# A graph layer's edges in fewer gathered columns, and kernel points with their scalings on ScalarE

## The chip, the cores and the metric

The program runs on one core of a Trainium2 chip. A core has five engines that run side by side: TensorE (PE in the rows; PEld is its weight load), VectorE (DVE), ScalarE (ACT), GpSimd (POOL) and SyncE (SP). The metric is the device time of one execution in microseconds; lower is better.

## The reference

Two layers work on an image `x` of 2 x 256 x 64 x 64. Layer 0 adds a state-space block, layer 1 a 3x3 convolution in Winograd form. After each, a graph attention layer with a mixture of experts is added. The change touches the edges of both graph layers and the weights of the convolution.

The graph has M = 8192 nodes (2 x 4096 tokens) and an edge list of 1,048,576 pairs drawn from 0 to 65535. An index beyond the last node reads the last node, and a sum into a node beyond the last is dropped:

```
e = leaky_relu(a_src[src] + a_dst[dst]);  ee = exp(e - max over dst)
alpha = ee / sum of ee over dst
agg = segment_sum(h[src] * alpha, dst)          # 4 heads x 4 experts
scores = layernorm(agg + b_gat) ...; two of four experts per token
```

So an edge counts only when dst < M (one in eight). Where src < M too (a near edge, one in 64) its source row is needed; where src lies beyond (a far edge) the source is always the last node, and only the number of such edges per node is needed.

The convolution first turns each 3x3 kernel into 6x6 points: `wt = einsum('ti,ocij,uj->octu', G, weight, G) * (1 - mask)`, with G = [1/4 0 0; -1/6 -1/6 -1/6; -1/6 1/6 -1/6; 1/24 1/12 1/6; 1/24 -1/12 1/6; 0 0 1].

## The kernel before

`build` runs phases one after another, with a barrier of all engines between them: state-space block, graph layer g0 (`graph_experts`), kernel points, Winograd convolution, graph layer g1. Inside a phase each engine has its own instruction list in the order of the code, and semaphores (`wait_ge`, `then_inc`) tie them together.

**Edges** (`edges_phase`, once in each graph layer). A partition holds 8192 edges as two rows of keys: `near_key` and `far_key`. A key grows as dst falls, so the largest keys of a row are the edges that count. Near edges: an earlier phase has picked the 16 largest keys of each of 32 chunks (512 per partition). `take_near` sorts: 22 rounds of MAX8 (`dve.max`, the eight largest) and MATCH_REPLACE8 (`dve.match_replace`, which clears them) give 176 columns, one edge of each partition in each, in falling order. `decode` splits a key into source, target and the target's low and high part. GpSimd then issues two gathers per column (line 1345), one row of `g.table` and one of `g.dst_table` for each partition. The columns are worked off in 16 groups of 11 (`NG`). For a group VectorE waits for its gathers and forms the weights (`exponents`, line 1441; `values`). For each column ScalarE makes the one-hot of the target's low part (`low_of`, lines 1379 and 1383) and VectorE the one-hot of the high part times the values (`near_ones`, line 1463), and TensorE adds their product into PSUM (`near`, line 1581, four matmuls that show as eight). Since the columns are sorted, a column's targets lie in a band, and `window(q)` limits the matmul to it: 40 to 240 elements wide, 27,200 in all 176. Four buffers lie between the makers and TensorE.

Far edges: a far row has 32 chunks of 256 keys, two per group. `extract` takes 7 rounds of eight from a chunk (lines 1411 and 1416), so a group has 112 far columns. ScalarE and VectorE split them into two parts (`nodes`, `split_nodes`, `fields`), and `far_ones` (line 1435) makes 16 far columns at a time into two 16-bit one-hots: a far unit, seven per group. `far` (line 1590) multiplies them in 16 small matmuls. VectorE's order in a group: after each column's near one-hot comes one extraction round of the next group (columns 0 to 6) and one far unit (columns 4 to 10). If a last slot that should be empty is filled, or an edge lies outside its window (`outside`, once, in the last groups), `g.more` is set, and a fallback (`rest_passes`) repeats the work for what is left.

**Kernel points** (`kernel_points_phase`). For each of two halves `expand` is called twice, along one axis on passes of 768 elements and along the other on passes of 1536; each call is 12 VectorE operations, each waiting for the one before. Then six passes multiply by `1 - mask`, which ScalarE has made.

## Time and profile before

| what | us |
| --- | --- |
| median of 3 runs (5816.89 to 5819.93) | 5819.5 |
| profiled execution | 5815.38 |
| its span, first to last instruction | 5813.8 |
| VectorE, TensorE, GpSimd, ScalarE busy in the span | 4337.9, 4456.7, 3459.5, 2635.5 |
| edges stage of g0, from 2609 | 580 |
| edges stage of g1, from 4545 | 580 |
| kernel points, VectorE's first operation at 3886.71 | 73 |

The trace belongs to one execution and is a little shorter than the median. Busy times are those of the whole span; what a stage is worth has to be read from the stage. Starts are in microseconds from the span's start, a row's second number is its duration, and a group of instructions has its mean in nanoseconds. Near, far and group numbers start at zero.

### The profile page before, as it was taken

The page shows a single profiled execution, that of the slowest core. Times are in us where ns is not written, and L with a number is a line of the kernel's source. Part 1 is how long each engine was busy: PE and PEld are TensorE (multiplying, and loading weights), DVE is VectorE, ACT ScalarE, POOL GpSimd, SP SyncE. Part 2 cuts the span into 40 slices and gives each one's busy share as a digit, 9 for nine tenths or more (in the row PEclk, how much of TensorE's full clock was granted, in tenths as well). Part 3 has the DMA queues.
Part 4 walks back from the last instruction along what each step waited for, and adds up shares of the span by engine and source line. Part 5 has one row for each costly group of instructions (what it writes and reads, how often), then busy time and mean ns, then how long its engine had stood idle before and what let it go on. Part 6 is the DMA issues. An engine that isn't in the chain of part 4 may idle for free. (4 is left out here: it accounts for less than half of the span.)

```text
span 5813.8 us, 62896 instructions
## 1 busy us (share of the span) xinstructions
PE 4456.7 (77%) x18614; PEld 2850.8 (49%) x18614; DVE 4337.9 (75%) x7043; ACT 2635.5 (45%) x4207; POOL 3459.5 (60%) x2267
## 2 busy tenths in 40 slices
PE   5788888888888888755767799935657377669997
PEld 2233333333333333335767688833544366658885
DVE  5988888888888889589877534456987988763444
ACT  5566666666666665354444232313316244423221
POOL 4888888888888889407885244420000588713444
PEclk7788888888888888886886899967878589769998
DMA  1111111111111111171000134441216300012444
GB/s 52 40 40 40 40 40 37 40 40 40 40 40 40 40 40 37 57 153 29 5 5 4 57 98 129 129 163 60 80 44 181 41 5 5 5 36 80 128 130 136
DMA packets 225608, 350.19 MB, mean 60 GB/s; under 512 B 80640, under 2 KB 130816, under 8 KB 222992
## 3 DMA queue, kind: packets, MB, share of 16 engines
q1 hardware_dynamic: 168976, 235.25, 13.8%
q0 software_dynamic: 56320, 111.36, 7.6%
q8 instruction: 124, 2.03, 0.2%
q14 instruction: 188, 1.54, 0.1%
HBM read 254.22 MB, written 92.27 MB: 60 GB/s over the span
## 5 line engine op out<-in xcount | busy, mean ns | idle before, releaser
L676 DVE TENSOR_TENSOR_SCAN mamba_hb<-mamba_dA,mamba_state,mamba_bank 128x512 f32<-128x512 f32 x1024 | 1255.0, 1267 | 71.4 <-ACT mamba_dA L560 17.0
L1581 PE MATMUL g_edges_near_sum<-g_edges_rhs,g_edges_lo 128*128 128x200 f32 (+10 forms) x2816 | 596.6, 373 | 261.9 <-DVE g_edges_rhs L1463 155.8
L258 POOL TENSOR_TENSOR mamba_hc_hi<-mamba_hb,mamba_c_ring 128x1024 f32<-128x1024 f32 x256 | 603.0, 2356 | 253.8 <-DVE mamba_hb L676 253.8
L672 DVE TENSOR_TENSOR mamba_bank<-mamba_dtu,mamba_bank 128x1024 f32<-128x1024 f32 x512 | 628.3, 1227 | 102.1 <-POOL mamba_dtu L243 30.9
L1581 PEld LDWEIGHTS g_edges_near_sum<-g_edges_rhs,g_edges_lo 128*128 128x128 f32 x2816 | 526.3, 244 | 285.2 <-issue 157.1
L560 ACT ACTIVATE mamba_dA<-mamba_dt,mamba_a_neg 128x512 f32<-128x512 f32 x1024 | 654.8, 711 | 4.1 <-POOL mamba_dt L238 3.0
L1751 POOL DMA_INDIRECT g_experts_xg<-g_rows,g_experts_ids x304 | 308.4, 1015 | 563.1 <-PE g_experts_bank L1808 437.5
L376 PE MATMUL mamba_bank<-mamba_hc_lo,mamba_ident 128*128 128x512 f32 x1024 | 588.6, 703 | 58.8 <-POOL mamba_hc_lo L254 58.8
L262 POOL TENSOR_TENSOR mamba_y_hi<-mamba_y_hi,mamba_hc_hi 128x1024 f32<-128x1024 f32 x256 | 601.6, 2350 | 20.2
L254 POOL TENSOR_TENSOR mamba_hc_lo<-mamba_hb,mamba_c_ring 128x1024 f32<-128x1024 f32 x256 | 602.1, 2352 | 4.0 <-DVE mamba_hb L676 4.0
L1819 PE MATMUL g_experts_bank<-g_experts_xs,g_experts_w 128*128 128x256 f32 x2432 | 555.0, 382 | 0.0
L1830 PE MATMUL g_experts_bank<-g_experts_w,g_experts_hid 128*128 128x256 f32 x2432 | 549.7, 379 | 0.0
L1345 POOL DMA_INDIRECT g_edges_rows_g<-g_table,g_edges_ends x352 | 464.9, 1321 | 119.5 <-issue 106.7
L2071 DVE TENSOR_TENSOR g_experts_yo<-g_experts_bank,g_experts_b 128x512 f32<-128x512 f32 x152 | 105.0, 691 | 564.2 <-PE g_experts_bank L1830 564.2
L1830 PEld LDWEIGHTS g_experts_bank<-g_experts_w,g_experts_hid 128*128 128x128 f32 x2432 | 462.2, 190 | 62.5
L1819 PEld LDWEIGHTS g_experts_bank<-g_experts_xs,g_experts_w 128*128 128x128 f32 x2432 | 454.1, 192 | 56.2
L1345 POOL DMA_INDIRECT g_edges_dst_g<-g_dst_table,g_edges_ends x352 | 386.8, 1099 | 107.3 <-issue 107.3
L362 PE MATMUL mamba_bank<-mamba_prj,mamba_ident 48*128 48x512 f32 x512 | 321.6, 711 | 132.7 <-DVE mamba_bank L672 132.7
L376 PEld LDWEIGHTS mamba_bank<-mamba_hc_lo,mamba_ident 128*128 128x128 f32 x1024 | 201.6, 217 | 433.9 <-issue 318.8
L1886 ACT ACTIVATE g_experts_hid<-g_experts_bank,g_experts_b 128x256 f32<-128x256 f32 x608 | 254.8, 470 | 317.5 <-PE g_experts_bank L1819 317.5
L1763 POOL DMA_INDIRECT g_experts_yg<-g_slots,g_experts_local_i x256 | 243.2, 950 | 227.5 <-DVE g_experts_acc L2079 145.2
L398 PE MATMUL mamba_bank<-mamba_y,mamba_w 128*128 128x512 f32 x512 | 269.4, 675 | 102.3 <-ACT mamba_u L518 90.2
(383 smaller groups left out, 7733.9 us busy)
## 6 DMA issues: line engine op xcount, KB each, us to landing
mamba_c_ring<-mamba_c_rows SPq DMA_DIRECT2D x128, 512.0 KB, 3.6
g_slots<-g_experts_yo SPq DMA_DIRECT2D x152, 256.0 KB, 2.1
g_features_xt<-x SPq DMA_DIRECT2D x32, 512.0 KB, 4.1
g_features_ends<-in_L_ffn_edge_index SPq DMA_DIRECT2D x32, 512.0 KB, 3.7
g_rows<-g_features_by_token POOLq DMA_DIRECT2D x32, 512.0 KB, 4.0
g_experts_xt<-x SPq DMA_DIRECT2D x32, 512.0 KB, 5.1
kernels_mask<-in_L_conv_mask SPq DMA_DIRECT2D x12, 768.0 KB, 8.5
mamba_xt<-in_x SPq DMA_DIRECT2D x16, 512.0 KB, 3.7
```

The costliest lines, as they stand in the source:

```text
L254: pool.tensor_tensor(hc_lo[:, n % 2], hb[:, n % 2, 0:HM], c, ALU.mult).then_inc(hlo_s, 1)
L258: pool.tensor_tensor(hc_hi[:], hb[:, n % 2, HM:MB], c, ALU.mult).then_inc(hhi_s, 1)
L262: pool.tensor_tensor(y_hi[:, b], y_hi[:, b], hc_hi[:], ALU.add).then_inc(yadd_s, 1)
L362: pe.matmul(bank[:, B_BANK + n % 2], ident[0:RW, k:k + 1].to_broadcast([RW, P]), prj[:, b], start=True, stop=True).then_inc(b_s, 1)
L376: mm = pe.matmul(bank[:, Y_BANK + m], ident[:], hc_lo[:, n % 2, m], start=False, stop=n == NS - 1)
L560: act.activation(dA[:, n % 2, m], dt[:, b, m], ACT.Exp, scale=a_neg[:, m, n:n + 1]).then_inc(dA_s, 1)
L672: dve.tensor_tensor(bank[:, DBU:DBU + HM], dtu[:, b, HM * h:HM * h + HM], bcast(bank[:, B_BANK + n % 2], HM), ALU.mult).then_inc(dbu_s, 1)
L676: dve.tensor_tensor_scan(out=hb[:, n % 2, m], data0=dA[:, n % 2, m], data1=bank[:, DBU + m % 2], initial=state[:, b, n, m:m + 1], op0=ALU. ...
L1345: pool.indirect_dma_start(out=out[:, q], out_offset=None, in_=table, in_offset=bass.IndirectOffsetOnAxis(ap=ends[:, e, q:q + 1].bitcast(U3 ...
L1581: mm = pe.matmul(near_sum[:, j, h0 * TW:h1 * TW], lo[:, q % BUFS, j * P:(j + 1) * P], rhs[:, q % BUFS, h0:h1].rearrange("p n c -> p (n c)" ...
L1819: mm = pe.matmul(bank[:, at, (f % 2) * SLOT:(f % 2 + 1) * SLOT], w_1[:, t % WB, kb, f * P:(f + 1) * P], xs[:, t % 2, kb], start=kb == 0, s ...
L1830: mm = pe.matmul(bank[:, DOWN + t % 2, u * C:(u + 1) * C], hid[:, t % 2, f, u * P:(u + 1) * P], w_2[:, t % WB, f], start=f == 0, stop=f == ...
```

## The change

Near edges: the sorting still takes 22 rounds. The first 18 give 144 columns as before; the other four go to a tile `tail` of 32 per partition. SP writes the tail to DRAM and reads it back so that one row holds the tails of 16 partitions (8 rows of 512). Eight more rounds on these rows take the 64 largest of each (`take_merged`, at column 5), and SP carries the 512 keys back as four columns over all partitions (144 to 147), decoded at column 30, whose window is the whole 320 elements. 148 columns stand in groups of 10; the last two groups have four columns each.

Far edges: five rounds per chunk instead of seven. What a chunk holds beyond 40 is picked from long rows, two halves of 4096 keys, two rounds each (`take_extra`); they are a seventeenth group of 32 far columns. The 82 units (16 x 5 + 2) are spread evenly over the first 140 columns (`units_at`), each with one extraction round of the next group ahead of it; the long rounds follow units 35, 37, 75 and 77, which stand at columns 61, 64, 129 and 133. The far fields are split at the last unit of each group. `outside` comes at column 140.

Kernel points: ScalarE does the scalings (by -1/6, 1/12, 1/6, 1/4) and the copy; VectorE keeps two sums and four additions per call.

```diff
-FAR_CHUNK, FAR_ROUNDS = EC // 32, 7
+FAR_CHUNK, FAR_ROUNDS = EC // 32, 5
...
-NEAR_ROUNDS = 22
-NEAR_COLS = 8 * NEAR_ROUNDS
+
+NEAR_ROUNDS, TAIL_ROUNDS = 18, 4
+NEAR_DIRECT, TAIL = 8 * NEAR_ROUNDS, 8 * TAIL_ROUNDS
+MERGE, MERGE_ROUNDS = 16, 8
+MERGED, BLOCKS = 8 * MERGE_ROUNDS, P // MERGE
+NEAR_COLS = NEAR_DIRECT + BLOCKS * MERGED // P
...
+NEAR_GROUP = 10
+NEAR_GROUPS = [(a, min(a + NEAR_GROUP, NEAR_DIRECT)) for a in range(0, NEAR_DIRECT, NEAR_GROUP)] + [(NEAR_DIRECT, NEAR_COLS)]
...
-NEAR_GROUP, FAR_GROUP = NEAR_COLS // GROUPS, FAR_COLS // GROUPS
+FAR_GROUP = FAR_COLS // GROUPS
...
+HALVES, HALF_ROUNDS = 2, 2
+HALF_SLOTS = 8 * HALF_ROUNDS
+EXTRA_SUBS = HALVES * HALF_SLOTS // FAR_SUB
...
-KEPT = PICKS + NEAR_COLS
+KEPT = PICKS + NEAR_COLS + MERGE * TAIL
...
+        UNITS = GROUPS * FAR_SUBS + EXTRA_SUBS
+
+        def units_at(q):
+            return range(q * UNITS // (NEAR_DIRECT - 4), (q + 1) * UNITS // (NEAR_DIRECT - 4)) if q < NEAR_DIRECT - 4 else ()
...
+            if q >= NEAR_DIRECT:
+                return 0, NHI
...
+                sp.wait_ge(near_max, NEAR_ROUNDS + TAIL_ROUNDS)
+                sp.dma_start(tail_d, tail[:]).then_inc(tail_out, 16)
+                sp.wait_ge(tail_out, 16)
+                sp.wait_ge(no_keys, 1)
+                sp.dma_start(to_merge, tail_d.rearrange("(b m) c -> b (m c)", m=MERGE)).then_inc(tail_in, 16)
+                sp.wait_ge(merge_max, MERGE_ROUNDS)
+                sp.dma_start(merged_d.rearrange("(b m) -> b m", m=MERGED), merged[:]).then_inc(merged_out, 16)
+                sp.wait_ge(merged_out, 16)
+                sp.dma_start(near_taken[:, 0, NEAR_DIRECT:NEAR_COLS], merged_d.rearrange("(p c) -> p c", p=P)).then_inc(merged_in, 16)
...
+                    if k < GROUPS:
+                        act.wait_ge(far_cleared, CHUNKS * FAR_ROUNDS * (k + 1))
+                        taken = far_taken[:, k * CHUNKS:(k + 1) * CHUNKS, :].rearrange("p c s -> p (c s)")
+                    else:
+                        act.wait_ge(extra_max, HALVES * HALF_ROUNDS)
+                        taken = far_extra[:].rearrange("p h s -> p (h s)")
...
+                for q in range(NEAR_COLS):
+                    if q == NEAR_DIRECT:
+                        act.wait_ge(ff_s, 2 * len(PARTS))
+                    low_of(q)
+                    for unit in units_at(q):
+                        k, j = divmod(unit, FAR_SUBS)
+                        if j == FAR_SUBS - 1 and k < GROUPS:
+                            nodes(k + 1)
+                            fields(k + 1)
+                    if q == NG:
+                        act.wait_ge(own_s, 5)
+                        act.activation(g.logits[:, 0:2], g.logits[:, 0:2], ACT.Exp).then_inc(own_exp, 1)
+                    k = group_of(q)
+                    if q == NEAR_GROUPS[k][1] - 1 and q + 1 < NEAR_COLS:
+                        weights(k + 1)
...
                 def decode(part):
-                    a, b = (8 * r for r in PARTS[part])
-                    here = slice(a, b)
-                    dve.wait_ge(near_max, PARTS[part][1])
+                    here = slice(*PARTS[part])
+                    if part < 2:
+                        dve.wait_ge(near_max, PARTS[part][1] // 8)
+                    else:
+                        dve.wait_ge(merged_in, 16)
...
-                def take_near(part):
-                    for r in range(*PARTS[part]):
+                def take_near(rounds):
+                    for r in rounds:
                         if r:
                             dve.wait_ge(near_cleared, r)
-                        dve.max(near_taken[:, 0, 8 * r:8 * r + 8], near_key[:, EC:EC + PICKS]).then_inc(near_max, 1)
+                        out = near_taken[:, 0, 8 * r:8 * r + 8] if r < NEAR_ROUNDS else tail[:, 8 * (r - NEAR_ROUNDS):8 * (r - NEAR_ROUNDS) + 8]
+                        dve.max(out, near_key[:, EC:EC + PICKS]).then_inc(near_max, 1)
                         dve.wait_ge(near_max, r + 1)
-                        dve.match_replace(near_key[:, EC:EC + PICKS], near_taken[:, 0, 8 * r:8 * r + 8], near_key[:, EC:EC + PICKS], 0.0).then_inc(near_cleared, 1)
+                        dve.match_replace(near_key[:, EC:EC + PICKS], out, near_key[:, EC:EC + PICKS], 0.0).then_inc(near_cleared, 1)
+
+                def take_merged():
+                    dve.wait_ge(tail_in, 16)
+                    for r in range(MERGE_ROUNDS):
+                        out = merged[:, 8 * r:8 * r + 8]
+                        if r:
+                            dve.wait_ge(merge_cleared, r)
+                        dve.max(out, to_merge).then_inc(merge_max, 1)
+                        dve.wait_ge(merge_max, r + 1)
+                        dve.match_replace(to_merge, out, to_merge, 0.0).then_inc(merge_cleared, 1)
+
+                def take_extra(h, r):
+                    n = h * HALF_ROUNDS + r
+                    keys, out = far_key[:, h * (EC // HALVES):(h + 1) * (EC // HALVES)], far_extra[:, h, 8 * r:8 * r + 8]
+                    dve.wait_ge(far_cleared, CHUNKS * FAR_ROUNDS * (h + 1) * (GROUPS // HALVES))
+                    if r:
+                        dve.wait_ge(extra_cleared, n)
+                    dve.max(out, keys).then_inc(extra_max, 1)
+                    dve.wait_ge(extra_max, n + 1)
+                    dve.match_replace(keys, out, keys, 0.0).then_inc(extra_cleared, 1)
...
                     dve.wait_ge(side_s, n_sides)
-                    dve.wait_ge(ff_s, 4)
+                    dve.wait_ge(ff_s, 6)
...
-                    dve.tensor_tensor(near_key[:, EC + PICKS:EC + KEPT], near_keys, below[:], ALU.mult).then_inc(back_s, 1)
+                    dve.tensor_tensor(near_key[:, EC + PICKS:EC + PICKS + NEAR_COLS], near_keys, below[:], ALU.mult).then_inc(back_s, 1)
                     dve.wait_ge(back_s, 4)
+                    dve.wait_ge(merge_cleared, MERGE_ROUNDS)
                     dve.tensor_reduce(full[:, 2:3], near_key[:, EC + PICKS:EC + KEPT], AX.X, ALU.max).then_inc(full_s, 1)
...
+                dve.memset(near_key[:, EC + PICKS:EC + KEPT], 0.0).then_inc(no_keys, 1)
                 dve.tensor_reduce(full[:, 0:1], picks[:, :, 8 * PICK_ROUNDS - 1], AX.X, ALU.max).then_inc(full_s, 1)
...
-                for part in range(len(PARTS)):
-                    take_near(part)
-                    decode(part)
-                dve.tensor_copy(full[:, 1:2], near_taken[:, 0, NEAR_COLS - 1:NEAR_COLS]).then_inc(full_s, 1)
-                dve.wait_ge(ff_s, 2 * len(PARTS))
-                dve.wait_ge(near_cleared, NEAR_ROUNDS)
+                take_near(range(0, 3))
+                decode(0)
+                take_near(range(3, NEAR_ROUNDS))
+                decode(1)
+                take_near(range(NEAR_ROUNDS, NEAR_ROUNDS + TAIL_ROUNDS))
+                dve.wait_ge(no_keys, 1)
+                dve.wait_ge(near_max, NEAR_ROUNDS + TAIL_ROUNDS)
+                dve.tensor_copy(full[:, 1:2], tail[:, TAIL - 1:TAIL]).then_inc(full_s, 1)
+                dve.wait_ge(ff_s, 4)
+                dve.wait_ge(near_cleared, NEAR_ROUNDS + TAIL_ROUNDS)
...
-                for k in range(GROUPS):
-                    more = k + 1 < GROUPS
-                    for c in range(NG):
-                        near_ones(k * NG + c)
-                        if more and c < FAR_ROUNDS:
-                            extract(k + 1, c)
-                        if far_at(c) >= 0:
-                            far_ones(k, far_at(c))
-                        if k == 0 and c == 9:
-                            own_logits()
-                        if k == GROUPS - 2 and c == 9:
-                            outside()
-                        if more and c == 8:
+                for q in range(NEAR_COLS):
+                    near_ones(q)
+                    for unit in units_at(q):
+                        k, j = divmod(unit, FAR_SUBS)
+                        if k + 1 < GROUPS:
+                            extract(k + 1, j)
+                        far_ones(k, j)
+                        for h in range(HALVES):
+                            first = ((h + 1) * GROUPS // HALVES - 1) * FAR_SUBS
+                            if unit in (first, first + 2):
+                                take_extra(h, (unit - first) // 2)
+                        if j == FAR_SUBS - 1 and k < GROUPS:
+                            split_nodes(k + 1)
+                    if q == 5:
+                        take_merged()
+                    if q == NG - 1:
+                        own_logits()
+                    if q == 3 * NG:
+                        decode(2)
+                    if q == NEAR_DIRECT - 4:
+                        outside()
+                    k = group_of(q)
+                    a, b = NEAR_GROUPS[k]
+                    if b < NEAR_COLS:
+                        if q == max(a, b - 2):
                             exponents(k + 1)
-                        if more and c == NG - 1:
-                            split_nodes(k + 1)
+                        if q == b - 1:
                             values(k + 1)
-                dve.tensor_reduce(full[:, 3:4], far_taken[:, :, slots - 1], AX.X, ALU.max).then_inc(full_s, 1)
+                dve.wait_ge(extra_max, HALVES * HALF_ROUNDS)
+                dve.tensor_reduce(full[:, 3:4], far_extra[:, :, HALF_SLOTS - 1], AX.X, ALU.max).then_inc(full_s, 1)
...
-                for k in range(GROUPS):
-                    for c in range(NG):
-                        near(k * NG + c)
-                        if far_at(c) >= 0:
-                            far(k * FAR_SUBS + far_at(c))
+                for q in range(NEAR_COLS):
+                    near(q)
+                    for unit in units_at(q):
+                        far(unit)
...
             def _(act):
+                def scale_inputs(q):
+                    (w0, w1, w2), n = stage(q)
+                    if q:
+                        act.wait_ge(made, 4 * q)
+                        act.wait_ge(ends_s, 2 * q)
+                    act.activation(parts[:, 0, 0:n], w1, ACT.Copy, scale=-1.0 / 6).then_inc(parts_s, 1)
+                    act.activation(parts[:, 1, 0:n], w1, ACT.Copy, scale=1.0 / 12).then_inc(parts_s, 1)
+
+                def scale_sums(q):
+                    (w0, w1, w2), n = stage(q)
+                    for k, f in enumerate((-1.0 / 6, 1.0 / 6)):
+                        act.wait_ge(summed, 2 * q + k + 1)
+                        act.activation(sums[:, k, 0:n], sums[:, k, 0:n], ACT.Copy, scale=f).then_inc(scaled, 1)
+
+                def ends_of(q):
+                    (w0, w1, w2), n = stage(q)
+                    act.activation(out_of(q, 0), w0, ACT.Copy, scale=0.25).then_inc(ends_s, 1)
+                    act.copy(out_of(q, 5), w2).then_inc(ends_s, 1)
...
                 act.wait_ge(one_s, 1)
-                for kb, t in chunks:
-                    act.wait_ge(mask_in[t], 16 * kb + 16)
-                    act.activation(mask[:, t], mask[:, t], ACT.Identity, scale=-1.0, bias=one[:]).then_inc(kept, 1)
+                act.wait_ge(loaded, 16 * KB)
+                for kb in range(KB):
+                    for q in (2 * kb, 2 * kb + 1):
+                        scale_inputs(q)
+                        scale_sums(q)
+                        ends_of(q)
+                    keep(kb)
...
-                def expand(w0, w1, w2, out, n):
-
...
+                def expand(q):
+                    (w0, w1, w2), n = stage(q)
+                    if q:
+                        dve.wait_ge(made, 4 * q)
+                        dve.wait_ge(ends_s, 2 * q)
+                    dve.tensor_tensor(sums[:, 0, 0:n], w0, w2, ALU.add).then_inc(summed, 1)
+                    dve.scalar_tensor_tensor(out=sums[:, 1, 0:n], in0=w0, scalar=0.25, in1=w2, op0=ALU.mult, op1=ALU.add).then_inc(summed, 1)
+                    for k in range(2):
+                        dve.wait_ge(parts_s, 2 * q + k + 1)
+                        dve.wait_ge(scaled, 2 * q + k + 1)
+                        dve.tensor_tensor(out_of(q, 2 * k + 1), sums[:, k, 0:n], parts[:, k, 0:n], ALU.add).then_inc(made, 1)
+                        dve.tensor_tensor(out_of(q, 2 * k + 2), sums[:, k, 0:n], parts[:, k, 0:n], ALU.subtract).then_inc(made, 1)
+
+                def apply_mask(kb):
+                    dve.wait_ge(made, 8 * (kb + 1))
+                    dve.wait_ge(ends_s, 4 * (kb + 1))
                     for t in range(TILE_IN):
                         n = kb * TILE_IN + t
                         dve.wait_ge(kept, n + 1)
                         dve.tensor_tensor(points[:, kb, :, t], points[:, kb, :, t], mask[:, t], ALU.mult).then_inc(masked, 1)
+
+                dve.wait_ge(loaded, 16 * KB)
+                for kb in range(KB):
+                    expand(2 * kb)
+                    expand(2 * kb + 1)
+                    apply_mask(kb)
                 dve.wait_ge(masked, KB * TILE_IN)
```

## Rows read from the trace of the kernel before

**Rows 1.** Stretches: length; PE, PEld, DVE, ACT, POOL busy (instructions); clock; DMA.
```profile
2609.00:3190.00 581.00, 403.00 (x3212) 374.99 (x3212) 474.58 (x1305) 250.28 (x401) 427.84 (x385) 0.76 0.10 13
4545.00:5125.00 580.00, 401.47 (x3212) 373.49 (x3212) 474.42 (x1305) 250.28 (x401) 427.33 (x385) 0.77 0.10 13
```

**Rows 2.** Waits of VectorE, first edges stage: total us, times, longest.
```profile
DVE g_edges_logit L1441 <- DMA g_edges_dst_g<-g_dst_table,g_edges_ends: 78.1, 14, 6.1
DVE g_edges_val L1454 <- ACT g_edges_val L1373: 9.1, 16, 0.6
```

**Rows 3.** Timeline of GpSimd: gathers 1, 23, 155, 177 and 352.
```profile
2616.48 1.03 POOL L1345 DMA_INDIRECT g_edges_rows_g<-g_table,g_edges_ends  x1 [6.40 <-DVE g_edges_hi_i L1476]
...
2644.08 0.94 POOL L1345 DMA_INDIRECT g_edges_rows_g<-g_table,g_edges_ends  x1 [0.30 <-issue]
...
2810.83 0.94 POOL L1345 DMA_INDIRECT g_edges_rows_g<-g_table,g_edges_ends  x1 [0.30 <-issue]
...
2845.24 0.94 POOL L1345 DMA_INDIRECT g_edges_rows_g<-g_table,g_edges_ends  x1 [0.30 <-issue]
...
3148.60 0.94 POOL L1345 DMA_INDIRECT g_edges_dst_g<-g_dst_table,g_edges_ends  x1 [0.30 <-issue]
```

**Rows 4.** Timeline of VectorE in the first group, columns 5 and 6.
```profile
2669.22 0.75 DVE L1411 MAX8 g_edges_far_taken<-g_far_key 128x8 f32<-128x256 f32 x2
...
2670.67 1.22 DVE L1435 TENSOR_TENSOR g_edges_far_lo<-g_edges_iota_wide,g_edges_field_b 128x2048 bf16<-128x2048 bf16 x1
...
2672.40 0.30 DVE L1463 SCALAR_TENSOR_TENSOR g_edges_rhs<-g_edges_iota_f,g_edges_hi_f,g_edges_val 128x80 f32<-128x80 f32 x1
```

**Rows 5.** Groups of VectorE's picks by shape, first edges stage: busy us, mean ns.
```profile
L1416 DVE MATCH_REPLACE8 g_far_key<-g_edges_far_taken,g_far_key 128x256 f32<-128x256 f32 x224 | 89.7, 407 | 0.0
L1411 DVE MAX8 g_edges_far_taken<-g_far_key 128x8 f32<-128x256 f32 x224 | 83.4, 413 | 0.0
...
L1485 DVE MAX8 g_edges_near_taken<-g_near_key 128x8 f32<-128x512 f32 x22 | 15.3, 694 | 0.7
L1487 DVE MATCH_REPLACE8 g_near_key<-g_edges_near_taken,g_near_key 128x512 f32<-128x512 f32 x22 | 14.9, 675 | 0.0
```

**Rows 6.** Timeline of TensorE, mid stage and towards its end.
```profile
2963.76 1.46 PE L1581 MATMUL g_edges_near_sum<-g_edges_rhs,g_edges_lo 128*128 128x180 f32 x8 [0.30 <-DVE g_edges_rhs L1463]
...
2985.40 2.74 PE L1581 MATMUL g_edges_near_sum<-g_edges_rhs,g_edges_lo 128*128 128x180 f32 x8 [5.38 <-DVE g_edges_rhs L1463]
2987.93 1.17 PE L1590 MATMUL g_edges_far_sum<-g_edges_far_hi,g_edges_far_lo 128*128 128x64 bf16 x16
...
3102.42 2.00 PE L1581 MATMUL g_edges_near_sum<-g_edges_rhs,g_edges_lo 128*128 128x100 f32 x8
```

**Rows 7.** Stretches of 20 us; granted clock is the third number from the end.
```profile
3020.00:3040.00 20.00, 15.32 (x133) 13.92 (x133) 19.38 (x62) 11.30 (x19) 16.04 (x14) 0.91 0.09 5
...
3160.00:3180.00 20.00, 20.00 (x153) 20.00 (x152) 12.15 (x19) 12.86 (x20) 0.00 (x0) 0.50 0.00 1
```

**Rows 8.** Timeline of the stage's end.
```profile
3150.93 0.20 DVE L1441 TENSOR_TENSOR g_edges_logit<-g_edges_rows_g,g_edges_dst_g 128x44 f32<-128x44 f32 x1 [5.95 <-DMA g_edges_dst_g<-g_dst_table,g_edges_ends]
...
3185.36 1.25 PE L1599 MATMUL g_edges_near_sum<-g_edges_zero_b 128*128 128x320 bf16 x4
...
3188.55 0.14 DVE L1565 TENSOR_SCALAR g_more<-g_edges_full 1x1 int32<-1x1 f32 x1
```

**Rows 9.** Timeline of VectorE in kernel points, first and last operations.
```profile
3886.71 0.56 DVE L2185 TENSOR_SCALAR kernels_half<-kernels_k 128x768 f32<-128x768 f32 x1 [13.80 <-DMA kernels_k<-in_L_conv_weight]
...
3949.21 10.10 DVE L2203 TENSOR_TENSOR points<-points,kernels_mask 128x1536 f32<-128x1536 f32 x6
```

**Rows 10.** Groups by shape in kernel points.
```profile
L2170 ACT ACTIVATE kernels_mask<-kernels_mask,kernels_one 128x1536 f32<-128x1536 f32 x12 | 18.9, 1575 | 94.5 <-DMA kernels_mask<-in_L_conv_mask 94.5
...
L2189 DVE TENSOR_TENSOR kernels_s<-kernels_s,kernels_half 128x1536 f32<-128x1536 f32 x4 | 7.0, 1757 | 0.1
...
L2189 DVE TENSOR_TENSOR kernels_s<-kernels_s,kernels_k 128x768 f32<-128x768 f32 x4 | 3.8, 958 | 0.1
```

117 lines of the change are left out of this document (54 added, 63 removed).

## The prediction

> **What bounds the kernel now.** I read the stretches first, to find the changed work, then the waits of VectorE inside it, then the timelines of GpSimd, VectorE and TensorE. The change touches two kinds of stage. The edges stage runs twice; the first lasts from 2609 to 3188.7 us and VectorE is busy for 475 us of it, GpSimd for 428 [rows 1, 8]. The second has the same edge list and the same program, so I cost one and double it. The kernel-points stage runs once.
>
> In the edges stage VectorE's largest wait is for gathered rows: 78.1 us in 14 waits, 5.6 each, at line 1441 [rows 2]. So GpSimd, which issues two gathers per column, sets the pace. It issued 352 gathers from 2616.48 to 3149.54. Undisturbed, 22 gathers took 27.60 us (2616.48 to 2644.08), or 1.2545 each; in a steady group they took 34.41 us (2810.83 to 2845.24) [rows 3]. The steady group holds seven far units (a far unit is the pair of 16-bit compares at line 1435), so a unit costs GpSimd 6.81/7 = 0.97 us. Over the stage it is less: 533.1 - 352 x 1.2545 = 91.5 us for 112 units, 0.82 each. I take 0.9. Beside VectorE's picks (MAX8, MATCH_REPLACE8) alone, as before 2644, gathers are undisturbed.
>
> VectorE's own time in a steady group is 34.4 - 5.6 = 28.8 us for 11 columns; that holds its short wait for ScalarE's exponential, 9.1 us in 16 groups [rows 2], which stays. A far unit takes 1.73 us (2670.67 to 2672.40), one extraction round of two far chunks 1.45 (2669.22 to 2670.67), a near one-hot about 0.3 [rows 4].
>
> **The gathers.** 148 columns instead of 176: 56 gathers less, 56 x 1.2545 = 70 us. Far units fall from 112 to 82 (16 groups of 5, and 2): 30 x 0.9 = 27 us. GpSimd's last gather is then issued near 2616.5 + 296 x 1.2545 + 80 x 0.9 = 3060. Before, the last group's rows arrived at 3150.9, 1.4 us after the last issue [rows 3, 8]. So GpSimd by itself gives 90 us.
>
> **VectorE in a group.** Ten columns hold 82/140 x 10 = 5.86 units: 28.8 - 1.14 x (1.73 + 1.45) - 0.3 = 24.9 us. GpSimd needs 25.1 + 5.86 x 0.9 = 30.4 us for ten. GpSimd still sets the pace, with 5.5 us to spare per group.
>
> **What is added to VectorE.** The merge is 8 rounds on rows of 512: 0.69 + 0.09 + 0.68 us and issue [rows 5], 1.5 a round, 12 us, at column 5. Four long picks work on rows of 4096, which no row shows. From 256 to 512 elements MAX8 rises from 413 to 694 ns and MATCH_REPLACE8 from 407 to 675 [rows 5]; carried on, 4.63 + 4.43 + 0.09 = 9.15 us a pick. The lower bound is nothing added per element beyond the row of 512 (1.4 us a pick), the upper sixteen rows of 256 (13.1 us); the straight line lies between and I take it: 18.3 us a pair. At the bounds a pair is 15 us less or 8 us more. The clearing of the spare columns and the third decode are eight operations, none longer than the row of 512 (0.69): between nothing and 5.5 us; most are 4 wide, so I take 2. The moved logits of the own edges and the group's small operations stay.
>
> VectorE is at column 5 at 2669 [rows 4]; to column 128 its work is 123 x 2.49 + 12 + 18.3 + 5 = 342, so 3011. GpSimd delivers columns 130 to 139 at 2616.5 + 280 x 1.2545 + 74 x 0.9 + 1.4 = 3036. So the merge and the first pair (columns 61 and 64) are hidden under the gathers, with 25 us to spare; without that cover they would cost 30.
>
> **The end.** The second pair stands at columns 129 and 133, and nothing hides it. From 3036 VectorE does one unit with extraction (3.2), three more units (5.2), six one-hots (1.8) and the pair (18.3): 3064. By then GpSimd is done, so the last gathers are no longer waited for; TensorE is late next. While a pick runs TensorE is idle 9 us; then ten near columns, four far units of 1.17 us and the four merged columns over all 320 columns are left. A near column 180 wide took 1.46 us, or 2.74 just after an idle stretch; one of 100 took 2.00 at the low rate [rows 6]. The granted clock was 0.91 in mid stage and 0.50 near the end [rows 7], that is between the two levels and at the lower. At the high one the rest is 10 x 1.05 + 4.7 + 4 x 2.6 = 26 us, at the low one 20 + 4.7 + 4 x 4.9 = 44. I take 36: low at first, higher in the wide columns. VectorE needs 46 - 28 = 18 us for the same columns (the 46 being eight units, an extraction round, 20 one-hots, two groups' small operations of 3.2 each, and the pair), beside it. The close, from the zeroing matmuls to the last flag, stays 3.3 us [rows 8]. The stage ends at 3064 + 36 + 3.3 = 3103, 85 us earlier. Twice: 170.
>
> The Trainium skill ("TensorE: Matmul & The Clock Gate", What's actually happening) says that the reduced clock is the default and that activity releases it. By that the idle picks could leave all of the tail at the low rate, and the sum would be 8 us worse per stage. The 2.74 us row after an idle stretch agrees with it, and the mean clock of 0.91 with such stretches in it speaks for a quick return.
>
> **The queues.** SP issues four small DMAs behind the weight loads; its only other work there is a wait for those loads. VectorE's 22 rounds of 1.5 us end near 2645, and it asks for the first result at column 5 (2669); a gather lands 1.4 us after its issue [rows 3, 8], so two hops fit in 24 us even at several times that. The merged columns are asked for at column 30 and their gathers are the last eight on GpSimd; behind them stand only the memsets that the outside test at column 140 needs, after 3064 in any case. On ScalarE the far fields now follow their unit at once, and its one-hots of the next column queue behind that wait; it is busy 250 us for 176 columns [rows 1], 1.42 a column against 2.5 on VectorE, and four buffers lie between, so it catches up; without that room a group's end would cost one column's 1.4 us.
>
> **Kernel points.** VectorE works from 3886.71 to 3959.31, one operation after another: 72.6 us [rows 9]. After: ScalarE scales. Its 1536-wide pass took 1.575 us; for 768 I take 0.87, a little over half. VectorE's pair operations take 0.96 and 1.757 [rows 10]. A call's chain is three ScalarE passes and four VectorE ones: 6.5 us at 768, 11.8 at 1536; the masks 10.1. First half 28.4, second 27.6 (its inputs are scaled during the masks), with gaps 57. These waits between two engines are new; what queues behind them is only the next call and the masks. Gain 16 us; 20 if ScalarE is all hidden, -10 if nothing overlaps.
>
> **The sum.** 170 + 16 = 186 us. The profiled execution took 5815.4 (span 5813.8); 5815.4 - 186 = 5629. The median of the runs is 4 above it, so 5633.
>
> **The rivals.**
> A. TensorE stays at its lower clock through the whole stage. A near column 180 wide then takes 2.53 us (2985.40 to 2987.93) [rows 6]; from column 5 on the windows of the code hold 25,790 elements, so 25,790/180 x 2.53 = 362 us, and 80 units of 1.17 add 94: 456 us from 2669 is 3125. With half of the second pair (9) and the close 3138, 50 us earlier: 5819.5 - 100 - 16 = 5703. For it: the idle stretches at each group. Against it: 0.91 in mid stage [rows 7], where near columns come as densely as they will. 8 in 100.
> B. Units spread out disturb GpSimd more, since each meets a fresh gather: at worst the unit's whole 1.73 us, (1.73 - 0.9) x 74 = 61 us more up to column 140, 5633 + 122 = 5755; half of that gives 5694. For it: the old order is a rhythm that repeats itself, in which gathers may have found a place. Against: 0.82 over the whole stage and 0.97 in a steady group lie close together [rows 3]. 12 in 100. The Trainium skill ("SBUF — State Buffer", SBUF: two separate sides) calls the port pair that VectorE and GpSimd share "an exclusive lock" and says that the loser fully blocks. By that 5755 is the end of this rival; the trace agrees that gathers are held up beside the 16-bit compares, by 0.97 us and not by 1.73.
> C. More is gained: long picks nearer to the lower bound and a fast tail. The end is then GpSimd's 3061 + 2 + 12 + 3, 110 us earlier: 5583. 12 in 100.
> D. Slower: the fallback after the stage runs. It is skipped now; it would run if a slot that must stay empty is filled. Its 96 columns alone gather 192 x 1.2545 = 241 us per stage, so at least 5633 + 482 = 6115. It decides from 177 near edges in a partition, 65 left over in a block of 16, or 17 in half a far row beyond 40 per chunk. Counted in the reference's edge list: 166, 22 and 9. 2 in 100.
> The forecast holds 66 in 100, by itself 5605 to 5665.
>
> **Range and chances.** 5580 to 5710 leaves out the worse parts of A and B, and D. A change of 0.2% is 12 us, about what runs of this kernel tell apart; every case but D gains five times that. Faster 0.97, same 0.01, slower 0.02.
>
> **What would show it.** Right: gathers end near 3060, rows wait (line of the logits) still VectorE's largest at 4 to 7 us a group until column 128; long picks of about 9 us; the stage 495 us; kernel points 57 us. Wrong: no waits for gathers (VectorE or TensorE paces), gathers stretched over 1.2 us a unit, long picks far off 9 us, or VectorE waiting at the merge.

## The result and the profile after

The changed kernel took 5662.0 us (median of four runs, 5656.6 to 5663.5) against 5819.7 (5816.9 to 5822.4) for the kernel before on the same chip: a ratio of 0.9725, interval 0.9713 to 0.9736, 158 us less. The prediction was 5633 with a range of 5580 to 5710: the direction and the range held, and 28 us of the gain forecast (186) did not come. The profiled execution has a span of 5661.4 us.

Where the time went, first the two edges stages (columns as in [rows 1]):

```profile
2617.00:3127.00 510.00, 324.55 (x2508) 298.03 (x2508) 415.55 (x1071) 213.32 (x347) 382.46 (x327) 0.77 0.10 14
4464.80:4973.60 508.80, 321.91 (x2508) 295.41 (x2508) 415.64 (x1071) 213.31 (x347) 381.30 (x327) 0.78 0.10 14
```

From GpSimd's first memset to VectorE's last flag the first stage took 509.9 us (2617.06 to 3126.95) instead of 579.0, the second 508.7 instead of 578.7: 69 and 70 us gained, where 85 each were forecast. The kernel points gained 18.6, where 16 were forecast. The first stage began 7.4 us later than in the trace of before; in the traces of all the kernels run here, whose code ahead of it is the same, it begins anywhere between 2609.5 and 2618.4, so this is no effect of the change.

VectorE's waits in the first stage (total us, times, longest), to set beside [rows 2]:

```profile
DVE g_edges_logit L1488 <- DMA g_edges_dst_g<-g_dst_table,g_edges_ends: 78.1, 9, 10.7
DVE g_edges_val L1501 <- ACT g_edges_val L1415: 2.6, 4, 1.3
```

The sum is that of before by chance; what counts is the length of one: up to 10.7 us, where 4 to 7 were forecast. So GpSimd still sets the pace, and by more than the forecast had it. Its timeline (first gather, two held ones, the last) says why; beside it VectorE's at the same place:

```profile
2624.51 1.03 POOL L1381 DMA_INDIRECT g_edges_rows_g<-g_table,g_edges_ends  x1 [7.02 <-DVE g_edges_hi_i L1525]
...
2951.25 2.30 POOL L1381 DMA_INDIRECT g_edges_rows_g<-g_table,g_edges_ends  x1 [0.31 <-issue]
2953.85 0.95 POOL L1381 DMA_INDIRECT g_edges_dst_g<-g_dst_table,g_edges_ends  x1 [0.30 <-issue]
2955.10 2.19 POOL L1381 DMA_INDIRECT g_edges_rows_g<-g_table,g_edges_ends  x1 [0.30 <-issue]
...
3094.28 0.94 POOL L1381 DMA_INDIRECT g_edges_dst_g<-g_dst_table,g_edges_ends  x1 [0.30 <-issue]
```

```profile
2950.92 1.21 DVE L1481 TENSOR_TENSOR g_edges_far_lo<-g_edges_iota_wide,g_edges_field_b 128x2048 bf16<-128x2048 bf16 x1
2952.05 0.68 DVE L1481 TENSOR_TENSOR g_edges_far_hi<-g_edges_iota_wide,g_edges_field_b 128x1024 bf16<-128x1024 bf16 x1
2952.65 0.42 DVE L1510 SCALAR_TENSOR_TENSOR g_edges_rhs<-g_edges_iota_f,g_edges_hi_f,g_edges_val 128x200 f32<-128x200 f32 x1
...
2954.43 1.22 DVE L1481 TENSOR_TENSOR g_edges_far_lo<-g_edges_iota_wide,g_edges_field_b 128x2048 bf16<-128x2048 bf16 x1
```

A far unit starts at 2950.92 and is done at 2952.65. The gather that starts inside it, at 2951.25, ends at 2953.55, 0.90 us after the unit, though alone it takes 0.94. The gather at 2953.85 starts beside extraction and is untouched, although the next unit begins at 2954.43, before it ends; the gather after it meets that unit. So the gather that a unit catches is held to the unit's end and then does nearly all of its work, and a unit costs GpSimd as much as is left of it when that gather comes. Of the 76 gathers that started inside a unit and were held, 58 ended 0.8 to 1.0 us after it. Another 16 ended 0.2 us or more later still; behind their units comes a short TENSOR_SCALAR or TENSOR_TENSOR instead of a near one-hot. Over the stage the gathers took 469.8 us from the first start to the last; 295 at 1.2545 would be 370.1, which leaves 99.7 us. Four of the 82 units start after the last gather, so that is 1.28 us for each of the other 78.

The end of the stage, VectorE's timeline (group wait, first and last pick of the second pair, last flag) and then the stretch behind the pair:

```profile
3073.99 0.20 DVE L1488 TENSOR_TENSOR g_edges_logit<-g_edges_rows_g,g_edges_dst_g 128x40 f32<-128x40 f32 x1 [8.39 <-DMA g_edges_dst_g<-g_dst_table,g_edges_ends]
...
3076.81 4.42 DVE L1555 MAX8 g_edges_far_extra<-g_far_key 128x8 f32<-128x4096 f32 x1
...
3095.11 4.41 DVE L1557 MATCH_REPLACE8 g_far_key<-g_edges_far_extra,g_far_key 128x4096 f32<-128x4096 f32 x1
...
3126.81 0.14 DVE L1653 TENSOR_SCALAR g_more<-g_edges_full 1x1 int32<-1x1 f32 x1
```

```profile
3099.44:3126.95 27.51, 24.60 (x183) 20.97 (x183) 17.67 (x53) 15.17 (x25) 0.00 (x0) 0.93 0.00 1
```

A pick is 4.42 and 4.41 us. Nothing hides the second pair, as forecast; behind it come 27.5 us, of which TensorE is busy for 24.6 at a granted clock of 0.93, almost its higher level (2.4 GHz). The kernel points (beside [rows 9]):

```profile
3823.28 0.96 DVE L2306 TENSOR_TENSOR kernels_sums<-kernels_k 128x768 f32<-128x768 f32 x1 [13.07 <-DMA kernels_k<-in_L_conv_weight]
...
3867.16 10.10 DVE L2320 TENSOR_TENSOR points<-points,kernels_mask 128x1536 f32<-128x1536 f32 x6
```

3823.28 to 3877.26 is 54.0 us, against 72.6 before.

### The profile page after: what moved, and what is told of

Its sections match the earlier page's. It is cut to its first block and busy times, and to the rows that moved or that the text cites. A ratio compares the mean times of both kernels' runs of the same rounds, so it can differ in the third digit from the quotient of the medians.

```text
span 5661.4 us, 59260 instructions
## 1 busy us (share of the span) xinstructions
PE 4301.6 (76%) x17206; PEld 2696.7 (48%) x17206; DVE 4200.4 (74%) x6551; ACT 2586.3 (46%) x4123; POOL 3366.8 (59%) x2151
## 5 line engine op out<-in xcount | busy, mean ns | idle before, releaser
L1669 PE MATMUL g_edges_near_sum<-g_edges_rhs,g_edges_lo 128*128 128x160 f32 (+11 forms) x2368 | 489.7, 366 | 325.4 <-DVE g_edges_rhs L1510 215.6
L1669 PEld LDWEIGHTS g_edges_near_sum<-g_edges_rhs,g_edges_lo 128*128 128x128 f32 x2368 | 429.3, 226 | 350.4 <-issue 221.4
L1381 POOL DMA_INDIRECT g_edges_dst_g<-g_dst_table,g_edges_ends x296 | 406.0, 1372 | 90.2 <-issue 89.6
L1381 POOL DMA_INDIRECT g_edges_rows_g<-g_table,g_edges_ends x296 | 354.4, 1197 | 103.6 <-issue 89.6
```

The source lines that it names most:

```text
L1381: pool.indirect_dma_start(out=out[:, q], out_offset=None, in_=table, in_offset=bass.IndirectOffsetOnAxis(ap=ends[:, e, q:q + 1].bitcast(U3 ...
L1669: mm = pe.matmul(near_sum[:, j, h0 * TW:h1 * TW], lo[:, q % BUFS, j * P:(j + 1) * P], rhs[:, q % BUFS, h0:h1].rearrange("p n c -> p (n c)" ...
```

## The experiments

The question was why a far unit costs GpSimd more here than before, and where else the forecast was off. In the table "held" is what the two gather groups of the first stage took beyond 0.945 us a gather, "held per unit" that sum over all units of the stage, "gathers" the time from the first start to the last (with their number), "stage" the time from the first memset to the last flag, all in us. The ratio is to the kernel before on the same chip; the medians come from several chips, so kernels are compared by their ratios.

| kernel | units | gathers | held | held per unit | stage | median | ratio, interval |
|---|---|---|---|---|---|---|---|
| before | 112 | 532.1 (352) | 93.4 | 0.83 | 579.0 | 5819.7 | 1 |
| changed | 82 | 469.8 (296) | 101.1 | 1.23 | 509.9 | 5662.0 | 0.9725, 0.9713 to 0.9736 |
| points undone | 82 | 469.2 (296) | 100.5 | 1.23 | 509.3 | 5680.7 | 0.9773, 0.9757 to 0.9789 |
| far part undone | 112 | 499.4 (296) | 130.7 | 1.17 | 527.8 | 5700.9 | 0.9810, 0.9794 to 0.9826 |
| merge undone | 82 | 536.8 (352) | 98.3 | 1.20 | 583.8 | 5805.3 | 0.9981, 0.9972 to 0.9991 |
| bunched | 82 | 436.4 (296) | 67.8 | 0.83 | 478.3 | 5597.9 | 0.9626, 0.9609 to 0.9642 |
| spare operation | 82 | 510.1 (296) | 141.4 | 1.72 | 550.3 | 5746.0 | 0.9886, 0.9869 to 0.9902 |
| spare first | 82 | 435.5 (296) | 66.8 | 0.81 | 475.7 | 5592.9 | 0.9612, 0.9596 to 0.9628 |
| spare as MAX8 | 82 | 436.4 (296) | 67.7 | 0.83 | 475.3 | 5599.3 | 0.9612, one execution |
| spare as add | 82 | 515.6 (296) | 147.0 | 1.79 | 555.8 | 5748.7 | 0.9869, one execution |
| picks early | 82 | 436.7 (296) | 68.0 | 0.83 | 465.3 | 5569.0 | 0.9571, 0.9555 to 0.9587 |

The held time of the changed kernel, for one, comes from these groups (busy us, mean ns): 201.2 + 179.7 - 296 x 0.945 = 101.2, within rounding of the table.

```profile
L1381 POOL DMA_INDIRECT g_edges_dst_g<-g_dst_table,g_edges_ends x148 | 201.2, 1359 | 45.1 <-issue 44.8 <-DMA g_edges_dst_g<-g_dst_table,g_edges_ends 0.3
L1381 POOL DMA_INDIRECT g_edges_rows_g<-g_table,g_edges_ends x148 | 179.7, 1214 | 51.8 <-issue 44.8 <-DVE g_edges_hi_i L1525 7.0
```

**Kernel points undone.** The function of before was put back, nothing else.

> The changed kernel with the kernel points computed as before. The stage took 54.0 us with ScalarE against 72.6 before; if nothing else is touched, the whole returns to 5662 + 18.6 = 5681. By the prediction's 16 us it would be 5678. Rival: part of the gain is only waiting moved to the stage behind, so less than 12 comes back, under 5674.

5680.7, as the theory had it (by the ratios 0.48% of before, 28 us, uncertain by some 11); the stage took 72.6 us again (3819.52 to 3892.12). The kernel points' 18.6 us are a gain of their own.

**Bunched.** The same units, other places: `extracts_at` gives two extraction rounds per column from a group's first column on, and `units_at`, rewritten, one unit per column in its last columns.

```
...
-                    for unit in units_at(q):
+                    for unit in extracts_at(q):
                         k, j = divmod(unit, FAR_SUBS)
                         if k + 1 < GROUPS:
                             extract(k + 1, j)
+                    for unit in units_at(q):
+                        k, j = divmod(unit, FAR_SUBS)
                         far_ones(k, j)
...
```

> The changed kernel with the same 82 far units, but in each group of ten columns first the extraction rounds, two per column, then the units in the last columns, one per column. Theory (phase): a gather that starts inside a unit is held until the unit has ended and then takes its 0.90 us, one that already runs is not held; so a unit costs GpSimd 0.48 us plus what is left of the gap since the last unit when whole gathers of 1.25 us are taken off. In the changed kernel the gaps are 1.8 to 2.25 us, 1.04 to 1.40 a unit; bunched they are 0.36, 0.84 a unit, and about 1.0 for the first of a group. Then gathers are held for about 70 us per stage instead of 100, the last one starts 440 us after the first instead of 470, and the time is 5662 - 2 x 27 = 5608. Rival 1 (a price per unit, whatever its place, 1.25): 100 us held, 5662. Rival 2 (TensorE): columns with a unit come every 2.1 us where TensorE needs 1.05 to 1.46 for the column and 1.17 for the unit, VectorE waits at its buffers, and half of the gain is lost, 5635.

Held 67.8 us, gathers 436.4, 5598: the theory's 70, 440 and 5608, a little better. The two groups of gathers here, to set beside those above:

```profile
L1396 POOL DMA_INDIRECT g_edges_rows_g<-g_table,g_edges_ends x148 | 173.8, 1174 | 51.8 <-issue 44.8 <-DVE g_edges_hi_i L1540 7.0
L1396 POOL DMA_INDIRECT g_edges_dst_g<-g_dst_table,g_edges_ends x148 | 173.7, 1174 | 45.1 <-issue 44.8 <-DMA g_edges_dst_g<-g_dst_table,g_edges_ends 0.3
```

Rival 1, a price that belongs to the unit, falls: the same 82 units cost 0.83 each. Rival 2 explains little: VectorE waits 7.5 us for TensorE's buffers in the stage (5.9 for the far ones, 1.6 for the near ones).

**Spare operation.** Work that nothing needs, placed between extraction and unit. `between` adds up the near one-hots since the last unit, so `n` is chosen to make the gap between two units 2.65 us; both inputs are one element read again and again.

```
...
                             extract(k + 1, j)
+                            n = int(960 * (2.65 - 1.45 - between - 0.13))
+                            if n > 16:
+                                dve.scalar_tensor_tensor(out=spare[:, 0:n], in0=..., scalar=1.0, in1=..., op0=ALU.mult, op1=ALU.add).then_inc(spare_s, 1)
                         far_ones(k, j)
...
```

> The changed kernel with work added: before a far unit VectorE does a spare 32-bit operation, nothing uses its result, long enough that 2.65 us lie between the end of the last unit and the start of this one; about 0.6 us each, near 45 us more of VectorE work per stage. Theory (phase): the gap is then just over two gathers, a unit costs 0.48 + 0.15 = about 0.65 us, gathers are held for 50 to 60 us per stage instead of 100; VectorE has more to do, so the time is between 5640 and 5670. Rival 1 (a price per unit): held 100 us as before, the last gather no earlier than 470 us after the first, and the time 5662 or more, up to 5750 where the 45 us are not covered by waits.

5746 and 141 us held: the theory as stated failed, and so did its rival, since the price did not stay at 1.23 but rose to 1.72, about the whole unit. VectorE's and GpSimd's timelines at one unit:

```profile
2938.99 0.86 DVE L1621 SCALAR_TENSOR_TENSOR g_edges_spare<-g_edges_iota_f 128x682 f32<-128x682 f32 x1
2939.77 1.22 DVE L1482 TENSOR_TENSOR g_edges_far_lo<-g_edges_iota_wide,g_edges_field_b 128x2048 bf16<-128x2048 bf16 x1
2940.90 0.69 DVE L1482 TENSOR_TENSOR g_edges_far_hi<-g_edges_iota_wide,g_edges_field_b 128x1024 bf16<-128x1024 bf16 x1
2941.51 0.80 DVE L1511 SCALAR_TENSOR_TENSOR g_edges_rhs<-g_edges_iota_f,g_edges_hi_f,g_edges_val 128x220 f32<-128x220 f32 x2
```

```profile
2938.39 0.94 POOL L1382 DMA_INDIRECT g_edges_rows_g<-g_table,g_edges_ends  x1 [0.30 <-issue]
2939.64 2.77 POOL L1382 DMA_INDIRECT g_edges_dst_g<-g_dst_table,g_edges_ends  x1 [0.31 <-issue]
```

The gather starts at 2939.64, 0.13 us before the unit and inside the spare operation, and ends at 2942.41, again 0.90 after the unit. The phase was as computed, but the gather that should have been under way was not let in. Two things could do that: the 0.13 us are too few, or the spare operation already held it.

**Spare first.** The two change places: first the spare operation, then `extract(k + 1, j)`, then the unit.

> The run with the spare operations once more, with the spare operation ahead of the extraction round instead of between it and the far unit; the gap between units stays 2.65 us and VectorE's work is the same. There, gathers that had started 0.12 us before a unit were held by it, 46 of 82, and 141 us were held per stage where the phase theory had 50 to 60. Theory A (what ran just before the unit decides): behind MATCH_REPLACE8, as in the kernel before, a gather that started 0.1 to 0.3 us earlier runs through; 50 to 70 us held, the last gather some 430 us after the first, and a time between 5630 and 5670. Theory B (a unit holds every gather that started less than 0.35 us before it, whatever ran in between): 140 us held as there, 5746.

5593: theory A, and by more than it said. The same operations in another order, 153 us apart. At one unit, VectorE and then GpSimd:

```profile
2894.80 0.40 DVE L1462 MATCH_REPLACE8 g_far_key<-g_edges_far_taken,g_far_key 128x256 f32<-128x256 f32 x1
2895.13 1.21 DVE L1482 TENSOR_TENSOR g_edges_far_lo<-g_edges_iota_wide,g_edges_field_b 128x2048 bf16<-128x2048 bf16 x1
```

```profile
2895.00 0.94 POOL L1382 DMA_INDIRECT g_edges_dst_g<-g_dst_table,g_edges_ends  x1 [0.30 <-issue]
2896.25 1.73 POOL L1382 DMA_INDIRECT g_edges_rows_g<-g_table,g_edges_ends  x1 [0.30 <-issue]
```

Again a gather starts 0.13 us before the unit; it now takes its 0.94, and the one caught is the next, late in the unit. (That one ends at 2897.98, 1.1 us after the unit and 0.90 after two TENSOR_SCALARs that follow this unit.) Units at a gap near 2.6 us cost 0.65 each (40 of them), as the phase theory had it. This kernel does 50.8 us more VectorE work per stage than the changed one (75 spare operations) and is faster; VectorE now waits for no gather at all.

**What may stand before a unit.** The spare operation directly before the unit again, as `dve.max` over n elements, and as a plain add of two tensors:

> The run with the spare operation directly before the far unit, with that operation made a MAX8 over as many elements (one tensor read, eight values written) instead of a two-operand arithmetic operation; VectorE's work and the gaps of 2.65 us stay. Behind MATCH_REPLACE8 gathers started 0.12 us before a unit ran through, behind the two-operand spare operation they were held. Theory A (the kind decides: a two-operand operation ahead of the unit leaves the gather no way in): behind MAX8 they run through, 60 to 75 us held per stage, about 5600. Theory B (only MATCH_REPLACE8 with its load of values ahead leaves room): held 140 us, about 5745.

> The same with the spare operation made a plain 32-bit add of two streamed tensors, directly before the unit. Both theories: 140 us held per stage, about 5745. Rival (it was the repeated single element that the first spare operation read): 60 to 75 us held, about 5600.

MAX8: 68 us held, 5599. Add: 147 us held, 5749. So what ran before the unit decides, and the repeated element does not. The count over a stage says it more plainly than one unit: of the gathers that started less than 0.35 us before a unit, 59 of 59 were held behind the spare operation and 60 of 60 behind the add, but only 1 of 62 behind the extraction round and 2 of 59 behind the MAX8. VectorE and GpSimd behind MAX8:

```profile
2896.72 0.46 DVE L1621 MAX8 g_edges_spare<-g_near_key 128x8 f32<-128x297 f32 x1
2897.10 1.21 DVE L1482 TENSOR_TENSOR g_edges_far_lo<-g_edges_iota_wide,g_edges_field_b 128x2048 bf16<-128x2048 bf16 x1
```

```profile
2896.98 0.94 POOL L1382 DMA_INDIRECT g_edges_rows_g<-g_table,g_edges_ends  x1 [0.30 <-issue]
```

And behind the add:

```profile
2898.10 0.46 DVE L1621 TENSOR_TENSOR g_edges_spare<-g_near_key 128x297 f32<-128x297 f32 x1
2898.48 1.22 DVE L1482 TENSOR_TENSOR g_edges_far_lo<-g_edges_iota_wide,g_edges_field_b 128x2048 bf16<-128x2048 bf16 x1
```

```profile
2898.24 2.87 POOL L1382 DMA_INDIRECT g_edges_rows_g<-g_table,g_edges_ends  x1 [0.30 <-issue]
```

The prices follow from a count, an estimate from these traces: from one unit's start to the next a whole number of gathers gets through, and what is left over is lost. With a gap of 0.31 us before a unit of 1.73 (the kernel before) that is 2.04 less one gather of 1.25, 0.79 (measured 0.80, 43 units); with 2.01 (the changed kernel) 3.74 less two, 1.23 (1.25, 50 units); with 2.58, 4.31 less three, 0.55 (0.65 behind extraction), or, where the third is not let in, less two, 1.80 (1.89 behind the spare operation).

**Which part is worth what.** The far side as before in the changed kernel (`FAR_ROUNDS` 7, no long picks, `EXTRA_SUBS` 0, 112 units spread over the same columns), and the near side as before (`NEAR_ROUNDS, TAIL_ROUNDS = 22, 0`, 176 columns, no merge):

> The changed kernel with the far side as before: seven extraction rounds, no long picks, 112 units, spread over the 140 columns; the merge and the kernel points stay. Theory (phase): gaps of 1.81 us mostly, 2.17 at times, 1.04 and 1.40 a unit, 1.13 x 110 = 124 us held instead of 100, so the gathers end 24 us later per stage; the pair of long picks that nothing hides is gone, some 18 us; 5662 + 2 x 6 = 5674, so the far part of the change alone is worth about nothing. Rival (0.9 us a unit, as predicted): 99 us held, gathers end as in the changed kernel, 18 us less behind them: 5626.

> The changed kernel with the near side as before, 22 rounds and 176 columns, no merge; the far change and the kernel points stay, the 82 units spread over 172 columns. Theory (phase): 56 gathers more, 70 us; two near one-hots between units, gaps of 2.2 us and more, 1.4 us a unit, 115 us held instead of 100; some 85 us per stage less the four merged columns of the end (7): 5662 + 2 x 78 = 5818. So the far change alone, spread as it is, brings nothing over before with the kernel points (5801). Rival (0.9 a unit): 72 us held, 5662 + 2 x (70 - 28 - 7) = 5732.

Without the far part 5701, without the merge 5805. So in the changed kernel the merge is worth 2.56% of before, 149 us (per stage of the traces 67 in the gathers and 7 behind the last one), and the far part 0.85%, 49 us (40 in the two stages of the traces), more than the 12 expected: the 30 units cost 30 us per stage when spread (130.7 against 101.1 held), and the end behind the last gather is 12 us shorter without the second pair (21.0 against 32.7), not 18. The row to stop at is the stage of the kernel without the merge: 583.8 us, longer than before's 579.0 with 30 units fewer, since 82 spread units hold gathers for 98 us and the 112 of before for 93. That is also why the parts add up to more than the 158 us gained (149, 49 and, for the kernel points, 19): the change spread the units as well, and against the bunched kernel that cost 1.0%, some 58 us.

**Picks early.** Bunched, extraction run ahead (seven rounds per group of columns), the picks no longer tied to the units:

```
+        PICK_AT = {52: (0, 0), 62: (0, 1), 112: (1, 0), 122: (1, 1)}
...
+            first, end = 7 * k, 7 * k + 7
...
+                    if q in PICK_AT:
+                        take_extra(*PICK_AT[q])
```

> The bunched kernel with the extraction run ahead, seven rounds per group of ten columns, and the four long picks at the first columns of four groups (52, 62, 112, 122), so that the second pair is done before the last gathers are waited for. Theory: VectorE waited 5 to 6.6 us in each of the last groups there, 24 us in four groups; the pair's 18 us fit in; the end comes up to 16 us sooner per stage, 5598 - 32 = 5566. Rival: VectorE, not GpSimd, bounds the last groups once it has the pair to do, and the pair is only moved; 5590 to 5600.

5569, against the theory's 5566: the second pair fits into VectorE's waits, of which 17.1 us are left in the stage (37.2 in the bunched kernel), and behind the last gather's start the stage lasts 21.2 us instead of 34.4.

```profile
DVE g_edges_logit L1506 <- DMA g_edges_dst_g<-g_dst_table,g_edges_ends: 17.1, 4, 6.6
```

With a ratio of 0.9571 it beats before by 4.3% and the changed kernel's 0.9725 by 1.6%.

## Why the prediction came out as it did

**GpSimd sets the pace: right.** Rows are waited for nine times, the last time for columns 130 to 139.

**1.2545 us a gather, 56 gathers less: right.** Twenty steps of the changed kernel take 25.1 us undisturbed (2624.51 to 2649.64); without the merge the gathers take 67 us more per stage, 70 forecast. (The rows of [rows 3] at 2810.83 and 2845.24 are gathers 133 and 155, not 155 and 177; there are 22 between them all the same.)

**The far unit at 0.9 us: this step failed.** It was read from before as a price of the unit, 0.82 to 0.97. (The 0.82 divides by all 112 units; nine start after the last gather, and over the other 103 it is 0.89.) It is a price of the place. The forecast gave the gathers 443 us and they took 471 with the last one: the far units cost 99.7 us where 80 x 0.9 = 72 were forecast, 28 more. Rival B named this, at 12 in 100, with 5694 for half of the worst; the price went up by 0.38 of the possible 0.83. Its reason was almost the one found: the old order is a rhythm. Before, 43 of the 103 units come after one near one-hot alone (a gap of about 0.3 us, 0.80 us each), as here, VectorE and then GpSimd:

```profile
2905.60 1.21 DVE L1435 TENSOR_TENSOR g_edges_far_lo<-g_edges_iota_wide,g_edges_field_b 128x2048 bf16<-128x2048 bf16 x1
2906.74 0.68 DVE L1435 TENSOR_TENSOR g_edges_far_hi<-g_edges_iota_wide,g_edges_field_b 128x1024 bf16<-128x1024 bf16 x1
2907.34 0.43 DVE L1463 SCALAR_TENSOR_TENSOR g_edges_rhs<-g_edges_iota_f,g_edges_hi_f,g_edges_val 128x220 f32<-128x220 f32 x1
2907.70 1.21 DVE L1435 TENSOR_TENSOR g_edges_far_lo<-g_edges_iota_wide,g_edges_field_b 128x2048 bf16<-128x2048 bf16 x1
```

```profile
2906.44 1.79 POOL L1345 DMA_INDIRECT g_edges_dst_g<-g_dst_table,g_edges_ends  x1 [0.30 <-issue]
2908.53 1.80 POOL L1345 DMA_INDIRECT g_edges_rows_g<-g_table,g_edges_ends  x1 [0.30 <-issue]
```

Another 30 have an extraction between (1.7 us, 0.98). Spread, most have an extraction and one or two one-hots between (1.7 to 2.3 us, 1.25 on the mean).

The Trainium skill ("SBUF — State Buffer", SBUF: two separate sides) says that of a VectorE operation with two SBUF inputs and a GpSimd operation that reads SBUF, the one that starts first has the shared port pair for the whole instruction and the other fully blocks; the prediction had taken this only as the far end of rival B. The runs agree with the page that a caught gather is blocked to the end, plus 0.90 us of its own. They differ in that a unit that starts 0.13 us into a gather keeps its 1.73 us. That it is this port that holds the gathers no run here shows.

**Merge and first pair hidden, 9.15 us a pick: right.** 8.9 measured, so the straight line through the shapes of 256 and 512 holds at 4096 within 3%, and VectorE had no wait at the merge.

**The second pair unhidden: right, the end too long.** From the rows of column 130 to the stage's end 67 us were forecast and 53 measured. Almost all of it is the tail on TensorE with the close: 27.5 us instead of 36 + 3.3, since the clock came back. A 120-wide column took 2.04 us just behind the picks and 1.12 some columns later. So the high end of the forecast's own bounds (26) was right and rival A, the lower clock throughout, was not: the granted clock was 0.83 from 2700 to 3060, 0.70 from there to the end of the picks, and 0.93 behind them. The Trainium skill's rule that the reduced clock is the default and that activity releases it ("TensorE: Matmul & The Clock Gate", What's actually happening) agrees with these rows, but not with the tail of the kernel before, which stayed at 0.50, the lower level (1.2 GHz), with TensorE busy throughout [rows 7]. The same stretch, from 26 to 4 us ahead of the last flag, in the kernel before, the kernel without the merge and the changed kernel:

```profile
3162.69:3184.69 22.00, 22.00 (x177) 22.00 (x177) 13.33 (x24) 10.23 (x16) 0.00 (x0) 0.50 0.01 1
3171.22:3193.22 22.00, 22.00 (x150) 22.00 (x150) 10.47 (x33) 11.05 (x18) 0.00 (x0) 0.50 0.00 1
3100.95:3122.95 22.00, 21.39 (x169) 18.71 (x169) 14.15 (x43) 15.17 (x25) 0.00 (x0) 0.95 0.00 1
```

All the other kernels have 0.84 or more there, in both stages. So the clock in the tail came with the merge; through what, no run here separates.

**Kernel points, 57 us: right, 54.0.** ScalarE's scaling passes took 0.83 us over 768 (0.87 assumed) and 1.47 over 1536 (1.575 assumed).

**The sum.** Gathers 28 late and the end 12 early make 16 per stage; twice that less 2.6 us of kernel points is, within rounding, the 28 us that the forecast was off. That it was no more is in part luck: the gathers alone would have made it 56, and a tail and kernel points that were forecast too long gave back half of that.

**Queues:** the merged columns and the fields came in time, no wait longer than 1.3 us falls on them.

**What stays open.** At a unit's end a waiting gather gets in although a two-operand one-hot follows at once (46 times in the first stage of the changed kernel); where a TENSOR_SCALAR or a TENSOR_TENSOR follows, it was kept out by that too in 16 of 24 cases, though TENSOR_SCALAR reads only one tensor. Between a two-operand spare operation and the unit it did not get in. Between the two compares of a unit it sometimes did: in the bunched kernel 51 of 72 caught gathers end 0.3 us after the unit, that is 0.9 after the first compare, and in the changed kernel 2 of 76. What decides at such a seam no run here separates.

## What to carry to other kernels

A stall that one engine puts on another is a property of the order, not only of the count: before costing it per item, line up both timelines and see which start meets which end. Beside a stream of gathers on GpSimd, keep VectorE's two-operand work together and put MAX8 or MATCH_REPLACE8 directly before it (no other one-operand work was tried there); count removed work at the price of the new places. Work that must not be waited for at a stage's end belongs where its engine already waits.

## What the runs showed of the hardware

A gather that starts inside a unit of two 16-bit compares is mostly held to its end and then takes 0.90 us (58 of 76 in the changed kernel, first stage). One that starts 0.13 us before a 1.73 us unit runs its 0.94 if MATCH_REPLACE8 or MAX8 ran before the unit, and takes 2.77 if a two-operand operation did. VectorE itself is not slowed: the compares take 1.21 and 0.68 us either way. Adding 50.8 us of VectorE work per stage thus made the kernel 1.2% faster in one order and 1.7% slower in the other (0.9612 and 0.9886 against 0.9725). A tail of 22 us in which TensorE was busy throughout was granted a clock of 0.50 in the two kernels without the merge.
